# Attention layer of a four-layer graph network: half of each zero mask made by ScalarE from the adjacency's bits, transposed probabilities evicted two PSUM banks at a time

### Which function is being tuned?

```python
x = layernorm(x + gru_layer(x, adj))
x = layernorm(x + hyperbolic_layer(x, adj))
x = layernorm(x + attention(x, adj, H_v))
x = layernorm(x + mlp_layer(x, adj))

def attention(emb, adj, H_v):
    s = (emb @ H_v)[:, 0]
    mask = adj != 0.0
    logits = jnp.where(mask, adj * s[None, :], -1e9)
    alpha = jax.nn.softmax(logits, axis=1)
    alpha = jnp.where(mask, alpha, 0.0)
    return alpha @ emb
```

### Which lines change?

ScalarE now makes the mask of one of the two halves of each row, two rows ahead of its use: `Relu(1e9 - 1e9 * bits)`, where `bits` is the fp32 word read as an unsigned integer, gives 1e9 for a zero and 0 for any other value. VectorE makes the mask of the other half (also positive now, and subtracted), and multiplies the row by the scores in two halves. The even rows' masks from ScalarE are of the first half, the odd rows' of the second; masks of consecutive rows share the middle buffer of `work`. The transposed tiles are evicted by one copy for two PSUM banks (1024 columns), in three pairs of banks into four SBUF buffers; before it was one copy a bank, four banks and four buffers. The exponentials come after the first and third pair. In the normalisation of a block, the product with the reciprocal sum and the residual add become four fused operations of 128 columns in place of two of 512. ScalarE's square root of the block before is placed at another point of its queue.

```diff
@@ -20,6 +20,7 @@
 
 FP32 = mybir.dt.float32
 FP32R = mybir.dt.float32r
+UINT32 = mybir.dt.uint32
 ALU = mybir.AluOpType
 ACT = mybir.ActivationFunctionType
 AX = mybir.AxisListType
@@ -44,12 +45,13 @@
 SMALL = {GRU: 5, HYPER: 6, ATTN: 1}
 
 
-GROUPS, TURN_BUFS, TURN_LEAD = TILES // QT, 4, 2
+PAIR = 2 * QT
+PAIRS, TURN_BANKS, TURN_BUFS, TURN_LEAD = TILES // PAIR, 3, 4, 2
 HALF_ROW = N // 2
 LOWEST = -3.0e38
 
 
-ATTN_ASK, ATTN_END, ATTN_SQRT = 2, 3, (1, 1)
+ATTN_ASK, ATTN_END, ATTN_SQRT = 2, 3, (1, 0)
 
 HALVES = 2 * CHUNKS
 HALF_QT, HI_BUFS, GRU_HI_BUFS = QT // 2, 8, 4
@@ -208,10 +210,18 @@
         bias_sq = sb("bias_sq", 2)
         aggT = sb("aggT", BW)
         sqT = sb("sqT", BW)
-        t = [sb(f"t{i}", BW) for i in range(6)]
+        t01, t01_at = sb_at("t01", 2, BW)
+        t45, t45_at = sb_at("t45", 2, BW)
+        t = [t01[:, 0, :], t01[:, 1, :], sb("t2", BW), sb("t3", BW), t45[:, 0, :], t45[:, 1, :]]
+        pair_t = [nc.alloc_sbuf_tensor_at(name, [P, 2 * BW], FP32, offset=at)
+                  for name, at in (("pair01", t01_at), ("pair45", t45_at))]
         score_row = xT
-        mask = work[:, 0:2, :].rearrange("p h w -> p (h w)")
-        turned = [work[:, 2 + i // QT, (i % QT) * BW:(i % QT + 1) * BW] for i in range(TURN_BUFS)]
+        mask = [work[:, k % 2:k % 2 + 2, :].rearrange("p h w -> p (h w)") for k in range(QT)]
+        act_mask = [work[:, 2 * (k % 2), :] for k in range(QT)]
+        dve_mask = work[:, 1, :]
+        turned = [work[:, 3, i * PAIR * P:(i + 1) * PAIR * P] for i in range(2)]
+        turned += [pair_t[i][:, :] for i in range(2)]
+        masked = sb("masked", 1)
         row_max = sb("row_max", 1)
         minus_max = sb("minus_max", 2, QT)
         half_sum = sb("half_sum", 2, 2, QT)
@@ -224,6 +234,8 @@
         acc = ctx.enter_context(nc.psum_tensor("acc", [P, 2, BW], FP32))
         epi = ctx.enter_context(nc.psum_tensor("epi", [P, 6, BW], FP32))
         e = [epi[:, i, :] for i in range(6)]
+        bank_pair = [epi[:, 2 * i:2 * i + 2, :].rearrange("p h w -> p (h w)")
+                     for i in range(TURN_BANKS)]
 
         adj_loaded = [sem(f"adj_loaded{c}") for c in range(CHUNKS)]
         adj_used = sem("adj_used")
@@ -246,6 +258,7 @@
         nodes_ready = sem("nodes_ready")
         hidden_lin = sem("hidden_lin")
         score_ready = sem("score_ready")
+        mask_ready = sem("mask_ready")
         logits_ready = sem("logits_ready")
         probs_ready = sem("probs_ready")
         probs_turned = sem("probs_turned")
@@ -490,35 +503,37 @@
             def attend(b, bank):
 
                 def turn(k, g):
-                    n = k * GROUPS + g
-                    if g % (GROUPS // 2) == 0:
-
-                        pe.wait_ge(probs_ready, b * (2 * QT) + (2 * k + 2 * g // GROUPS + 1))
-                    if not (first and n < TURN_BUFS):
-
-                        pe.wait_ge(turn_copied, b * (QT * GROUPS) + (n - TURN_BUFS + 1))
+                    n = k * PAIRS + g
+                    if g % (PAIRS // 2) == 0:
+
+                        pe.wait_ge(probs_ready, b * (2 * QT) + (2 * k + 2 * g // PAIRS + 1))
+                    if not (first and n < TURN_BANKS):
+
+                        before = 0 if n == 0 else n - TURN_BANKS + 1
+                        pe.wait_ge(turn_copied, b * (QT * PAIRS) + before)
                     row = ring[:, 2 * k:2 * k + 2, :, :].rearrange("p c q w -> p (c q w)")
-                    for q in range(QT):
-                        j = g * QT + q
-                        last = nc.tensor.transpose(e[g % TURN_BUFS][:, q * P:(q + 1) * P],
+                    for i in range(PAIR):
+                        j = g * PAIR + i
+                        bank_of = e[2 * (n % TURN_BANKS) + i // QT]
+                        last = nc.tensor.transpose(bank_of[:, i % QT * P:(i % QT + 1) * P],
                                                    row[:, j * P:(j + 1) * P], ident[:, :])
                     last.then_inc(probs_turned, 1)
 
                 def aggregate_group(k, g):
-                    n = k * GROUPS + g
-                    pe.wait_ge(turn_copied, b * (QT * GROUPS) + (n + 1))
-                    for q in range(QT):
-                        j = g * QT + q
+                    n = k * PAIRS + g
+                    pe.wait_ge(turn_copied, b * (QT * PAIRS) + (n + 1))
+                    for i in range(PAIR):
+                        j = g * PAIR + i
                         last = mm(acc[:, bank, k * P:(k + 1) * P],
-                                  turned[g % TURN_BUFS][:, q * P:(q + 1) * P],
+                                  turned[n % TURN_BUFS][:, i * P:(i + 1) * P],
                                   x_hyper[:, j, :], start=j == 0, stop=j == TILES - 1)
-                    if g % (GROUPS // 2) == GROUPS // 2 - 1:
+                    if g % (PAIRS // 2) == PAIRS // 2 - 1:
 
                         last.then_inc(adj_used, 1)
 
                 first = isinstance(b, int) and b == 0
 
-                every = [(k, g) for k in range(QT) for g in range(GROUPS)]
+                every = [(k, g) for k in range(QT) for g in range(PAIRS)]
                 for n in range(len(every) + TURN_LEAD):
                     if n < len(every):
                         turn(*every[n])
@@ -656,15 +671,27 @@
                                      accum_out=half_sum[:, b % 2, h, k:k + 1])\
                     .then_inc(probs_ready, 1)
 
+            def zeros_masked(b, k):
+
+                b, k = (b + 1, k - QT) if k >= QT else (b, k)
+                c = 2 * k + k % 2
+                act.wait_ge(adj_loaded[c], b * 16 + (ATTN * BLOCKS + 1) * 16)
+                bits = ring[:, c, :, :].rearrange("p q w -> p (q w)").bitcast(UINT32)
+                nc.scalar.activation(act_mask[k], bits, ACT.Relu, bias=masked[:, :], scale=NEG)\
+                    .then_inc(mask_ready, 1)
+
             def attn(b, last=False):
                 for k in range(QT):
-                    for g in range(GROUPS):
-                        act.wait_ge(probs_turned, (b * QT + k) * GROUPS + (g + 1))
-                        nc.scalar.activation(turned[g % TURN_BUFS][:, :], e[g % TURN_BUFS][:, :],
+                    if not (last and k + 2 >= QT):
+                        zeros_masked(b, k + 2)
+                    for g in range(PAIRS):
+                        n = k * PAIRS + g
+                        act.wait_ge(probs_turned, b * (QT * PAIRS) + (n + 1))
+                        nc.scalar.activation(turned[n % TURN_BUFS], bank_pair[n % TURN_BANKS],
                                              ACT.Copy).then_inc(turn_copied, 1)
 
-                        if g in (1, 5) and not (last and k == QT - 1):
-                            exponentials(b, k + 1, g // (GROUPS // 2))
+                        if g % (PAIRS // 2) == 0 and not (last and k == QT - 1):
+                            exponentials(b, k + 1, g // (PAIRS // 2))
                         if (k, g) == ATTN_SQRT and not (isinstance(b, int) and b == 0):
                             small(small_before(ATTN, b - 1) + 1, ACT.Sqrt)
 
@@ -739,6 +766,8 @@
             for b in (BLOCKS, BLOCKS + 1):
                 for c in range(CHUNKS):
                     hyper(b, c)
+            for k in range(2):
+                zeros_masked(0, k)
             for h in range(2):
                 exponentials(0, 0, h)
             attn(0)
@@ -1051,11 +1080,19 @@
                 row = ring[:, 2 * k:2 * k + 2, :, :].rearrange("p c q w -> p (c q w)")
                 for h in range(2):
                     dve.wait_ge(adj_loaded[2 * k + h], b * 16 + (ATTN * BLOCKS + 1) * 16)
-                ts(mask, row, 0.0, NEG, ALU.is_equal, ALU.mult)
-                then(tt(row, row, score_row[:, :], ALU.mult))
+                own, other = k % 2, 1 - k % 2
+                for h in (other, own):
+                    half = ring[:, 2 * k + h, :, :].rearrange("p q w -> p (q w)")
+                    score = score_row[:, h * HALF_ROW:(h + 1) * HALF_ROW]
+                    if h == other:
+                        ts(dve_mask, half, 0.0, -NEG, ALU.is_equal, ALU.mult)
+                    else:
+                        dve.wait_ge(mask_ready, b * QT + (k + 1))
+                    last = tt(half, half, score, ALU.mult)
+                then(last)
                 then(v.tensor_tensor_reduce(
-                    out=row, in0=row, in1=mask, scale=1.0, scalar=LOWEST,
-                    op0=ALU.add, op1=ALU.max, accum_out=row_max[:, :]))
+                    out=row, in0=row, in1=mask[k], scale=1.0, scalar=LOWEST,
+                    op0=ALU.subtract, op1=ALU.max, accum_out=row_max[:, :]))
                 ts(minus_max[:, b % 2, k:k + 1], row_max[:, :], -1.0, None,
                    ALU.mult).then_inc(logits_ready, 1)
 
@@ -1078,8 +1115,10 @@
                 ts(neighbours, minus_max[:, b % 2, :], -NEG, None, ALU.is_lt)
                 then(v.reciprocal(total, total))
                 then(tt(total, total, neighbours, ALU.mult))
```

(7 more changed lines are left out.)

### Where does the old version spend its time?

How to read it: one execution, slowest core, us unless ns; L and a number is a source line. 1 busy time by engine, 2 the same in 40 slices (tenths; PEclk the granted TensorE clock), 3 DMA queues, 4 the chain that set the end, 5 groups by cost and what they waited for, 6 DMA issues and landing times.

```text
span 2078.1 us, 28544 instructions
## 1 busy us (share of the span) xinstructions
PE 1881.7 (91%) x9132; PEld 1468.2 (71%) x9132; DVE 1796.6 (86%) x2846; ACT 1308.3 (63%) x1593; POOL 0.9 (0%) x7
## 2 busy tenths in 40 slices
PE   7989988688872988988889999999999999999997
PEld 3545554465552987988887888887878888878785
DVE  0787887799989999999969989888899988899997
ACT  1655553555543766766677777677777766777773
POOL 0000000000000000000000000000000000000000
PEclk9999999899985989999999999999999999999998
DMA  9755565576750544544458999999999999999993
GB/s 395 285 215 202 189 225 179 192 256 249 267 202 0 191 154 143 183 159 156 151 201 335 339 346 338 345 346 346 338 345 339 345 341 345 344 347 343 355 352 115
DMA packets 75809, 545.50 MB, mean 263 GB/s; under 512 B 8544, under 2 KB 8544, under 8 KB 9824
## 3 DMA queue, kind: packets, MB, share of 16 engines
q1 hardware_dynamic: 75744, 544.58, 71.4%
HBM read 542.45 MB, written 2.10 MB: 262 GB/s over the span
## 4 chain that ended last, share of the span: by engine, by line
PE 55%; DVE 38%; issue 5%; ACT 1%; DMA 1%; DVEq 1%; SPq 0%
PE acc L337 48%; DVE ring L1056 7%; DVE ring L791 7%; PE epi L337 7%; DVE adj_lo L791 5%; DVE t L791 4%; DVE work L794 4%; DVE sc L791 2%; DVE sc L794 2%; DVE work L791 2%; DVE stats L802 1%; DMA ring<-in_adj 1%; DVE t L794 1%; DVE mv L805 0%; PE epi L359 0%
## 5 line engine op out<-in xcount | busy, mean ns | idle before, releaser
L791 DVE TENSOR_TENSOR adj_lo<-ring,adj_hi 128x1024 fp32r<-128x1024 f32 x766 | 887.8, 1218 | 105.2 <-ACT adj_hi L700 102.8
L700 ACT ACTIVATE adj_hi<-ring 128x1024 fp32r<-128x1024 f32 x766 | 756.9, 1050 | 92.7 <-PE acc L337 90.8
L337 PE MATMUL acc<-adj_hi,value_hi 128*128 128x512 f32 x1280 | 534.3, 417 | 5.0 <-DVE adj_lo L791 4.8
L337 PE MATMUL acc<-adj_hi,value_lo 128*128 128x512 f32 x1280 | 500.4, 391 | 0.0
L337 PE MATMUL acc<-adj_lo,value_hi 128*128 128x512 f32 x1280 | 500.1, 391 | 0.0
L337 PE MATMUL acc<-x_gru,work 128*128 128x128 f32 x2048 | 285.0, 286 | 43.9 <-ACT work L663 43.8
L337 PEld LDWEIGHTS acc<-x_gru,work 128*128 128x128 f32 x2048 | 260.9, 200 | 51.5 <-ACT work L663 51.0
L337 PEld LDWEIGHTS acc<-adj_hi,value_hi 128*128 128x128 f32 x1280 | 241.0, 188 | 72.1 <-DVE adj_lo L791 15.6
L337 PEld LDWEIGHTS acc<-adj_lo,value_hi 128*128 128x128 f32 x1280 | 241.0, 188 | 65.9 <-issue 18.8
L337 PEld LDWEIGHTS acc<-adj_hi,value_lo 128*128 128x128 f32 x1280 | 240.5, 188 | 51.0
L663 ACT ACTIVATE work<-epi 128x512 f32<-128x512 f32 x256 | 141.7, 593 | 87.8 <-PE epi L503 87.7
(11 more groups left out here) (131 smaller groups left out, 1737.0 us busy)
## 6 DMA issues: line engine op xcount, KB each, us to landing
ring<-in_adj SPq DMA_DIRECT2D x448, 1024.0 KB, 4.8
ring<-in_adj_rows SPq DMA_DIRECT2D x64, 1024.0 KB, 5.0
xT<-in_x_feats SPq DMA_DIRECT2D x1, 2048.0 KB, 26.6
out<-x_gru SPq DMA_DIRECT2D x8, 256.0 KB, 5.5
x_in<-in_x_nodes SPq DMA_DIRECT2D x1, 1792.0 KB, 9.6
w<-in_weights SPq DMA_DIRECT2D x1, 1024.0 KB, 12.9
brow<-in_rows SPq DMA_DIRECT2D x1, 320.0 KB, 14.6
x_in<-in_x_nodes SPq DMA_DIRECT2D x1, 256.0 KB, 3.2
```

Of the source, the lines that this page charges most:

```text
L337: return nc.tensor.matmul(o, lhsT, rhs, start=start, stop=stop)
L700: nc.scalar.activation(adj_hi[hi_buffer(p, c, h)][:, :, :], ring[:, c, part, :], ACT.Copy).then_inc(hi_ready, 1)
L791: return v.tensor_tensor(o, a, b, op)
```

### What were the times without the change?

| | |
|---|---|
| time of the kernel, median of 3 runs | 2075.25 us (2071.56 to 2076.85) |
| the profiled execution: its own time / its span in the trace | 2079.85 us / 2078.1 us |
| TensorE busy (matmul) | 1881.7 us, 91% |
| VectorE busy | 1796.6 us, 86% |
| ScalarE busy | 1308.3 us, 63% |
| HBM read | 542.45 MB, 262 GB/s over the span |
| a chunk of a row (1 MB) from its issue to its landing, median | 5.0 us |
| chain that ended last | PE 55%, DVE 38%, issue 5%, ACT 1%, DMA 1% |

### What happened to the run time?

Run time went down by 1.6%.

The kernel after takes 2040.72 us (median of 4 runs, 2038.43 to 2041.53), against 2074.39 us for the kernel before in the same comparison (4 runs, 2071.56 to 2076.85). The ratio is 0.9839, 95% interval 0.9823 to 0.9854: 33.7 us less.

A forecast was written before the change was run, and what follows sets the result against it. VectorE was taken to set the attention layer's pace. Mask and product save 30 us over 32 rows, normalisation and copies nothing; less 2 us for new waits, 28 us saved gives 2047 us, range 2037 to 2068.

The forecast's parts named there:

- The mask and the product: Each attention row on VectorE: halved mask saves 1.05 us, split product adds about 0.1; 30 us saved over 32 rows.
- The fused normalisation: Normalisation of a block on VectorE: four fused operations cost about what the two wide ones did, so no gain.
- The allowance for new waits: At the attention block edges: 2 us taken off the saving for new waits.
- ScalarE and TensorE fit under VectorE: Attention row: ScalarE rises from 8.8 to 10.3 us, TensorE stays at 10.9, both under VectorE's about 12.0.
- The two-bank copies buy nothing by themselves: ScalarE's copies of transposed tiles: the new grouping gains nothing alone, as they wait on TensorE 53.3 us of the stretch.
- The rival mechanism: ScalarE's odd-row masks wait for the second chunk: 14.1 us on half the rows, about 2110 us; chance of slower 0.06.

### Why was the prediction right, and where its sum was off?

**The main cause.** The attention layer is paced by VectorE, and the change shortens VectorE's work by 4.3 us in each block of four rows: the block went from 52.65 to 48.4 us, VectorE's busy time in it from 50.4 to 46.2 us. ScalarE's taking over half of each mask is what does it: that part alone, put into the kernel before, took 2044.76 us, 29.7 of the 33.7 us. Making VectorE's half mask twice in the kernel after cost 39.0 us, 1.22 us in each of 32 rows, nearly all of the 1.26 us that was added.

**The mask and the product (right).** The prediction took 1.05 us a row off for the mask and added 0.1 us for splitting the product, 0.95 in all and 30 us over 32 rows. The mask went from 2.21 to 1.14 us from start to start (1.07) and the product from 4.45 to 4.53 (0.08). With the mask alone, the stretch from the first mask pass to the last reduction went from 406.5 to 374.7 us, 31.8 us or 0.99 a row; by the medians that kernel gained 29.7 us, and the 2.1 us between the two figures stay unexplained. The prediction read a block as 52.0 us, but that was the width of the window it looked at: from first reduction to first reduction a block took 52.65 us, a row 13.2 and not 13.0, and it went to 12.1. The fixed start of a large VectorE pass that was guessed at 0.1 us is 0.07 to 0.08 here. The Trainium skill, "Vector Engine (DVE) Microarchitecture Reference", section "Measured stream behaviour on trn2", gives about 75 ns an instruction after overlap; the traces agree. A whole mask pass cost only 2.21 us beside 4.45 for a product of the same width, which is why half a mask frees 1.1 us and not 2.2. The Trainium skill, "VectorE: DVE Perf Modes", section "The perf-mode tier table", has fp32 `tensor_scalar` in SBUF at twice the rate of `tensor_tensor`, 1227 against 2293 ns for 2048 columns. The trace has 1227 and 2284 ns.

**The fused normalisation (missed).** The prediction put four fused operations of 128 columns level with two wide ones of 512. They take 1.15 us and the two took 1.58, the wait between them included; the pass over 512 columns is streamed once and not twice, and the dependent wait of 0.16 us is gone. After a somewhat longer wait ahead of it 0.3 us a block stays, about 2 us in all. The kernel with everything but ScalarE's mask took 2071.42 us, 3.0 us less than before (ratio 0.9989, interval 0.9979 to 0.9999), in a block shorter by 0.3 us. Its stretch from the first mask pass to the last reduction was 2.0 us shorter; that this is the fused operations was read from the trace, they were not run alone.

**The allowance for new waits (missed).** 2 us were taken off the gain for waits at the block edges. None came: VectorE has 0.0 us idle before its products and 0.2 us before its masks in 200 us. With 31.8 us for the mask, 2.0 for the fused operations and nothing taken off, the sum is 33.8 us for that stretch, where the traces have 33.9; by the medians it is 29.7 for the mask and 3.0 for the rest, and 33.7 for the whole. The forecast was 28, so the time came out 6 us under 2047, inside the range; the two terms that missed lie on the same side, and did not cancel.

**ScalarE and TensorE fit under VectorE (right).** ScalarE was forecast at 10.3 us a row and measured 41.2 us a block over two blocks, 10.3 a row, and 10.2 over six. TensorE was forecast at 10.9 us a row and measured 11.2 over two blocks, in a row of 12.1. ScalarE has room even beyond that: an extra pass of 1.15 us in each row on ScalarE left the time at 2041.31 us, with ScalarE busy 95% of two blocks.

**The two-bank copies buy nothing by themselves (right but for about 1 us).** With everything but ScalarE's mask, ScalarE is busy 33.8 us a block in place of 36.0, and inside the layer it all became waiting, most of it for VectorE's row maxima. The prediction's reason was that the copies wait on TensorE. That wait fell, from 42.1 to 26.1 us in 200 us, and the one for the maxima grew from 18.5 to 43.8 us. At the layer's end the kernels with wide copies reach the next layer 0.9 us sooner (24.1 us after the last reduction, against 25.0), which no run isolates. The copies are not needed for the mask: with single-bank copies and the mask on ScalarE the block of 48.65 us is only 0.3 us longer, the fused operations' share.

**The rival mechanism (did not occur).** ScalarE, in order, was to stand at the mask of an odd row until its chunk had landed, for 2110 us. In the kernel after, ScalarE stood for a chunk once in the 32 mask passes, for 0.3 us. The step that failed in this rival is when the chunk is asked for. It is released when TensorE is done with the row four before, which is up to a row's work before ScalarE comes to its mask, and loading takes 5.0 us. From the fourth block on, the chunks of the odd rows had landed 1.4 to 6.5 us before their mask pass began. The margin is not large, though.

**No new table loads.** The mask is a Relu between exponentials, and the loads stayed at two a block, one for the square root and one for the exponential, of 1.28 us each. The Trainium skill, "ScalarE: Activation LUTs", section "Table sets: the hidden batching unit", says that cheap functions such as relu are in every set; the trace agrees, in that no load comes just before a mask pass.

### What carries over to other kernels?

Find the engine whose large passes have no idle time before them, and price a change by that engine's start-to-start times alone; here a rise of 5.2 us a block on ScalarE, for 4.3 us off VectorE, was a plain gain, though the moved pass is slower there (2.0 us against 1.14), because ScalarE and TensorE had the room. A cheaper copy on an engine that waits is for the most part only a longer wait, which its releaser in the waits shows. To see whether such an engine could still take work, add some: here ScalarE took on one more pass a row, was busy 95% of the block, and the time had not moved (2040.72 to 2041.31 us). Where it would begin to move was not measured.

### What did the runs show of the hardware?

ScalarE reads fp32 words as uint32 at no cost: 2006 ns for 128 x 2048 with the conversion, 2006 ns for the fp32 exponential of that shape. A copy from PSUM over two banks takes 1018 ns against 593 for one, so 0.17 us is saved a pair when timed alone. But copies that run back to back overlap: three single ones took 1.55 us in the trace before, 0.52 each, and the wide copies saved less. ScalarE's busy time over the whole execution fell from 1308.3 to 1292.0 us where only the rest of the change was in, and from 1362.4 to 1351.1 us between the mask alone and the whole change: 16.3 and 11.3 us for 128 wide copies, about 0.1 us each.
